# A two-layer graph network on one core: layer two's scaling factors kept on chip and multiplied by VectorE, and the eleventh row's statistics taken for two blocks at once

## The edit

GpSimd's `factors` is gone. A new array `F` holds the factors of all 98 blocks and 11 rows: layer one's reciprocal of the degree is written into its own-row columns (formerly into `rc`, a ring of five), and the numbers of `DISL` go into its draw columns. In layer two VectorE multiplies the draw columns by the gathered column 128 in place (`factors1`), and `scales1` reads `F`. For all blocks of layer two but the first two, the eleventh row's statistics are left to the odd block, where one instruction takes those of both; before, each block had one of its own that read the row twice.

```diff
-        DISL = sb("DISL", [P, DRAWS, NB])
+        F = sb("F", [P, NB, ROWS])
-        factor = sb("factor", [P, max(RING), ROWS])
-        rc = sb("rc", [P, HT, BT])
@@ GpSimd @@
-            def factors(turn, off, n):
-                i, s, _ = place(1, turn, off)
-                for k in range(n):
-                    _, q, uses = place(1, turn, off + k)
-                    pool.wait_ge(x_loaded[q], (uses + len(range(q, NB, RING[0]))) * 16)
-                    pool.sem_inc(idx_seen[1], 1)
-                    pool.wait_ge(gathered[q], landed(1, q, turn, off + k))
-                    pool.sem_inc(idx_seen[1], 1)
-                if not first(i, RING[1]):
-                    pool.wait_ge(scale_made, lots(turn, off) - RING[1] // 2)
-                    pool.sem_inc(idx_seen[1], 1)
-                ...
-                nc.gpsimd.tensor_tensor(factor[:, s:s + n, 0:BT], of_own, of_own, ALU.mult)
-                nc.gpsimd.tensor_tensor(factor[:, s:s + n, BT:ROWS], of_got,
-                                        DISL[:, :, bass.ds(i, n)].rearrange("p k b -> p b k"), ALU.mult
-                                        ).then_inc(factored, 1)
             def step(l, turn, off):
                 ...
-                if l == 1 and together(turn, off + 2):
-                    ...
-                    factors(turn, off + 2, together(turn, off + 2))
@@ ScalarE @@
-                    nc.scalar.copy(DISL[:, :, c], scratch[:, 0:DRAWS, :]).then_inc(s_coded, 1)
+                    nc.scalar.copy(F[:, c, BT:ROWS].rearrange("p n k -> p k n"), scratch[:, 0:DRAWS, :]).then_inc(s_coded, 1)
-                nc.scalar.activation(made(0, off % HR[0])[:, :, D], rc[:, off % HT, :], ACT.Sqrt).then_inc(dis_ready, 1)
+                nc.scalar.activation(made(0, off % HR[0])[:, :, D], F[:, i, 0:BT], ACT.Sqrt).then_inc(dis_ready, 1)
@@ VectorE, stats @@
-                for r in range(0, ROWS, 2):
+                in_twos = l == 1 and not first(i, 2)
+                for r in range(0, ROWS - in_twos, 2):
                     ...
+                if in_twos and off % 2 == 1:
+                    at = (ROWS - 1) * XW
+                    last = V.bn_stats(ST[:, s - 1:s + 1, ROWS - 1, :], X[:, s - 1:s + 1, at:at + D].rearrange("p s c -> p c s"))
                 last.then_inc(st_ready[l], 1)
@@ VectorE @@
+            def factors1(turn, off, n):
+                i, s, _ = place(1, turn, off)
+                if first(i, 1):
+                    dve.wait_ge(s_coded, 2 * TB)
+                of_got = X[:, s:s + n, BT * XW:ROWS * XW].rearrange("p n (k d) -> p n k d", k=DRAWS)[:, :, :, D]
+                V.tensor_tensor(F[:, bass.ds(i, n), BT:ROWS], F[:, bass.ds(i, n), BT:ROWS], of_got, ALU.mult
+                                ).then_inc(factored, 1)
@@ scales1 @@
-                V.tensor_tensor(scale[:, s:s + n, 0:ROWS], rstd[:, s:s + n, 0:ROWS], factor[:, s:s + n, 0:ROWS], ALU.mult
+                V.tensor_tensor(scale[:, s:s + n, 0:ROWS], rstd[:, s:s + n, 0:ROWS], F[:, bass.ds(i, n), :], ALU.mult
                                 ).then_inc(scale_made, 1)
@@ scaled (layer one) @@
-                by = of_half(rc[:, off % HT, :].rearrange(...).to_broadcast([P, BT, P]), g)
+                by = of_half(F[:, i, 0:BT].rearrange(...).to_broadcast([P, BT, P]), g)
@@ inverse_counts (layer one) @@
-                if not first(i, HT):
-                    dve.wait_ge(dis_ready, i - HT + 1)
-                V.reciprocal(rc[:, off % HT, :], summed(off, 1)[:, 1, 2 * P:2 * P + BT]).then_inc(counts_read, 1)
+                V.reciprocal(F[:, i, 0:BT], summed(off, 1)[:, 1, 2 * P:2 * P + BT]).then_inc(counts_read, 1)
@@ VectorE, step1 @@
                     stats(1, turn, off + 3)
                 n = together(turn, off + 2)
+                if n:
+                    factors1(turn, off + 2, n)
                 if there(1, turn, off - 2):
                     finish1(turn, off - 2, 0)
```

More of the change, by code:

```diff
@@ L620, in last_row @@
                 nc.gpsimd.tensor_scalar(h, h, 0.0, None, ALU.max).then_inc(row_ready, 1)
-            def factors(turn, off, n):
-                i, s, _ = place(1, turn, off)
-                for k in range(n):
-                    _, q, uses = place(1, turn, off + k)
-                    pool.wait_ge(x_loaded[q], (uses + len(range(q, NB, RING[0]))) * 16)
-                    pool.sem_inc(idx_seen[1], 1)
-                    pool.wait_ge(gathered[q], landed(1, q, turn, off + k))
-                    pool.sem_inc(idx_seen[1], 1)
-                if not first(i, RING[1]):
-                    pool.wait_ge(scale_made, lots(turn, off) - RING[1] // 2)
-                    pool.sem_inc(idx_seen[1], 1)
-                of_own = X[:, s:s + n, 0:BT * XW].rearrange("p n (j d) -> p n j d", j=BT)[:, :, :, D]
-                of_got = X[:, s:s + n, BT * XW:ROWS * XW].rearrange("p n (k d) -> p n k d", k=DRAWS)[:, :, :, D]
-                nc.gpsimd.tensor_tensor(factor[:, s:s + n, 0:BT], of_own, of_own, ALU.mult)
-                nc.gpsimd.tensor_tensor(factor[:, s:s + n, BT:ROWS], of_got,
-                                        DISL[:, :, bass.ds(i, n)].rearrange("p k b -> p b k"), ALU.mult
-                                        ).then_inc(factored, 1)
             def step(l, turn, off):
@@ L643, in step @@
                     last_row(turn, off + 1)
-                if l == 1 and together(turn, off + 2):
-                    if first(place(1, turn, off + 2)[0], 1):
-                        pool.wait_ge(s_coded, 2 * TB)
-                        pool.sem_inc(idx_seen[1], 1)
-                    factors(turn, off + 2, together(turn, off + 2))
                 if l == 1 and there(l, turn, off + 1) and by_pool(off + 1):
@@ L1408, in scaled @@
                 bank = out0(off, g)[:, :].rearrange("p (a k b) -> p a k b", a=2, k=2)
-                by = of_half(rc[:, off % HT, :].rearrange("p (a b) -> p a b", b=1).to_broadcast([P, BT, P]), g)
+                by = of_half(F[:, i, 0:BT].rearrange("p (a b) -> p a b", b=1).to_broadcast([P, BT, P]), g)
                 V.tensor_tensor(bank, bank, by, ALU.mult).then_inc(n_scaled[g], 1)
```

## The program it belongs to

```python
def _L0(x, edge_index, W_self, b_self, W_neigh, b_neigh):
    row, col = edge_index
    out = x @ W_self.T + b_self
    neigh = x[col] @ W_neigh.T + b_neigh
    agg = segment_sum(neigh, row, num_segments=n)
    count = clip(segment_sum(ones, row, num_segments=n), 1.0, None)[:, None]
    return out + agg / count

def _L1(x, edge_index):
    src, dst = edge_index
    deg = segment_sum(ones, dst, num_segments=n)
    dis = where(deg > 0, deg ** (-0.5), 0.0)
    msgs = x[src] * (dis[src] * dis[dst])[:, None]
    return relu(segment_sum(msgs, dst, num_segments=n))

edge_index = stack([src, dst])
x = x + _L0(maximum(layernorm(x), 0), edge_index, ...)
x = x + _L1(maximum(layernorm(x), 0), edge_index)
```

## Baseline

| what | value |
|---|---|
| time, median of three runs | 1193.75 us |
| the profiled execution's own time | 1191.59 us |
| its span | 1189.8 us |
| TensorE busy, share of span | 851.3 us, 72% |
| VectorE busy | 1045.1 us, 88% |
| ScalarE busy | 1033.9 us, 87% |
| GpSimd busy | 783.7 us, 66% |
| stretch 100 to 600 us (layer one): TensorE, VectorE, ScalarE, GpSimd busy | 491.4, 479.3, 482.3, 337.1 us of 500 |
| stretch 900 to 1000 us (layer two): the same | 44.8, 87.9, 89.2, 77.2 us of 100 |
| DMA share and rate, 900 to 1000 us | 0.86, 267 GB/s |
| granted TensorE clock, layer one and layer two | 1.00 and 0.50 of full speed |
| one two-row statistic of VectorE (L1360), mean | 415 ns, 1176 of them |

### One profiled run, no edit

How to read it: one execution, slowest core, us unless ns; L and a number is a source line. 1 busy time by engine, 2 the same in 40 slices (tenths; PEclk the granted TensorE clock), 3 DMA queues, 4 the chain that set the end, 5 groups by cost and what they waited for, 6 DMA issues and landing times.

```text
span 1189.8 us, 32033 instructions
## 1 busy us (share of the span) xinstructions
PE 851.3 (72%) x10194; PEld 772.0 (65%) x10292; DVE 1045.1 (88%) x2871; ACT 1033.9 (87%) x2679; POOL 783.7 (66%) x1034
## 2 busy tenths in 40 slices
PE   1488999999999999999999952444444444444444
PEld 1378999999999999999899952343343343334343
DVE  6889999999999999999988636888888888888886
ACT  1579999999999999999989926988888988889896
POOL 3735667766767767766656127777777777777771
PEclk6699999999999999999999985555555555555555
DMA  6326666666666766666655244888888888888884
GB/s 207 117 74 182 195 203 194 203 201 193 204 191 201 208 188 203 209 189 202 195 182 180 90 183 126 281 269 274 272 259 268 280 262 266 280 262 265 273 273 185
DMA packets 76797, 252.46 MB, mean 212 GB/s; under 512 B 16114, under 2 KB 16484, under 8 KB 76676
## 3 DMA queue, kind: packets, MB, share of 16 engines
q1 hardware_dynamic: 57412, 210.46, 54.8%
q0 software_dynamic: 19264, 40.48, 13.3%
HBM read 146.50 MB, written 104.37 MB: 211 GB/s over the span
## 4 chain that ended last, share of the span: by engine, by line
PE 32%; POOL 21%; issue 19%; ACT 16%; DVE 8%; POOLq 2%; DMA 1%; SPq 0%; ACTq 0%; DVEq 0%
POOL X L663 17%; ACT work L771 12%; PE p_O L958 11%; PE p_O L946 8%; PE p_T L901 5%; PE p_T L920 4%; DVE ST L1360 3%; ACT area L787 2%; POOL work L600 2%; PE p_T L864 1%; DVE area L1419 1%; POOL factor L636 1%; PE p_O L954 1%; ACT p_T L771 1%; ACT area L795 1%
## 5 line engine op out<-in xcount | busy, mean ns | idle before, releaser
L771 ACT ACTIVATE work<-X,shift,scale 128x128 f32<-128x128 f32 x1231 | 504.0, 486 | 1.8 <-DVE shift L1394 1.8
L1360 DVE BATCH_NORM_STATS2 ST<-X 128x6 f32<-128x256 f32 x1176 | 405.8, 415 | 14.3 <-DMA X<-x_table 7.0
L663 POOL DMA_INDIRECT X<-in_x,IDX x294 | 290.1, 987 | 101.2 <-issue 70.9
L663 POOL DMA_INDIRECT X<-x_table,IDX x294 | 285.6, 971 | 92.8 <-issue 89.9
L1000 PE MATMUL p_O<-work 32*128 32x128 f32 x1600 | 156.2, 436 | 150.2 <-ACT work L771 78.5
L1000 PEld LDWEIGHTS p_O<-work 32*128 32x128 f32 x1600 | 135.3, 323 | 164.2 <-issue 116.8
L1000 PE MATMUL p_T<-work 32*128 32x128 f32 x1536 | 150.0, 436 | 125.5 <-POOL work L604 70.2
L946 PE MATMUL p_O<-wnT,area 128*128 128x128 f32 x1568 | 216.9, 282 | 8.0 <-DVE area L1419 7.8
L1000 PEld LDWEIGHTS p_T<-work 32*128 32x128 f32 x1536 | 130.0, 323 | 138.4 <-issue 118.4
L958 PEld LDWEIGHTS p_O<-wsT,area 128*128 128x128 f32 x1568 | 206.0, 192 | 7.3
L958 PE MATMUL p_O<-wsT,area 128*128 128x128 f32 x1568 | 206.6, 275 | 5.1
(11 more groups left out here) (158 smaller groups left out, 913.8 us busy)
## 6 DMA issues: line engine op xcount, KB each, us to landing
x_table<-area SPq DMA_DIRECT2D x98, 528.0 KB
X<-x_table SPq DMA_DIRECT2D x98, 528.0 KB, 4.6
X<-in_x SPq DMA_DIRECT2D x98, 512.0 KB, 4.2
out_x<-area SPq DMA_DIRECT2D x98, 512.0 KB, 5.5
X<-in_x,IDX POOLq DMA_INDIRECT x294
X<-x_table,IDX POOLq DMA_INDIRECT x294
es<-in_src SPq DMA_DIRECT2D x1, 488.5 KB, 3.6
ed<-in_dst SPq DMA_DIRECT2D x1, 488.5 KB, 4.4
```

The lines of the kernel that those rows point to most:

```text
L663: nc.gpsimd.indirect_dma_start(got(s)[:, k, 0:w], None, table, bass.IndirectOffsetOnAxis(ap=IDX[:, s, k:k + 1], axis=0)).then_inc(gathered ...
L771: last = nc.scalar.activation(o, row(l, s, r), ACT.Relu, bias=shift[:, s, r:r + 1], scale=scale[:, s, r:r + 1])
L1360: last = V.bn_stats(ST[:, s, r:r + 2, :].rearrange("p r k -> p (r k)"), of)
```

## Forecast, written ahead of the run

GpSimd's instruction stream was taken to bound layer two, TensorE layer one; 49 pairs x 0.36 us = 17.6 us less gives 1176 us, range 1168 to 1186 us.

## Timing with the edit

New time over old: 0.9862, so faster.

| what | before | after |
|---|---|---|
| time, median (four runs each) | 1193.22 us | 1177.26 us |
| range of the runs | 1192.63 to 1194.19 us | 1175.01 to 1178.08 us |
| ratio, 95% interval | | 0.9862 (0.9845 to 0.9880) |
| span of the profiled execution | 1189.8 us | 1175.1 us |
| GpSimd's pair of blocks, mean of 45 in layer two | 9.41 us | 9.11 us |

The pair is measured from one row scaling of GpSimd (its `last_row1`) to the next. A long gather is one over 1.1 us; every other pair also has a small copy of indices, and the medians of those pairs are 9.41 and 9.06 us. Before, 45 pairs lie between 739.04 and 1162.32 us, after, between 738.95 and 1148.92 us. Layer one did not move: both kernels begin the count at the same time. The loop gave 423.3 - 410.0 = 13.3 us, and the stretch from its last pair to the end of the span gave 1.3 us more (27.5 and 26.2 us).

The account below looks back on a forecast made before the run.

Parts of the forecast that it names:

- GpSimd's instruction stream: Layer two: bounds the kernel at 9.38 us a pair of blocks, falling to about 9.02 us, and stays the bound.
- The term: Layer two: two small GpSimd instructions leave its stream, 0.36 us a pair, over 49 pairs 17.6 us.
- VectorE's freed wait: Layer two: VectorE's scale no longer waits 0.51 us a pair for the factor; GpSimd stays the bound.
- the other loop: Layer two: the loop between ScalarE and VectorE loses 0.51 us and could run at 8.87 us a pair.
- the rival in which this wait sets the pace: Layer two: the ScalarE and VectorE loop sets the pace, 49 x 0.51 us = 25 us won, 1169 us; no chance given.
- This statistic wins nothing by itself.: Layer two, VectorE: one statistic of 0.415 us less a pair more than pays for the new multiply, without gain by itself.
- The multiplication moved to VectorE: Layer two: the new VectorE multiply, some 0.2 us, goes where VectorE waits for the square roots anyway.
- The DMA queues: If the faster pace meets the DMA queues, at a share of 0.86 already, about half is lost; no chance given.
- The strongest way to slower: Layer two: VectorE's multiply and register-addressed operands cost more than the freed 0.51 us, say 0.2 us a pair, 1204 us; slower 0.04.

## Review

### Why the prediction was right

**What bounds layer two.** The prediction said that GpSimd's instruction stream bounds it, because its gathers waited for nothing but their issuing. This held, and it is the main cause of the gain: the change takes two small multiplications out of GpSimd's stream. Over the same 45 pairs of blocks they took 16.3 us before, 0.36 us a pair, and 0 after, and the pairs together became 13.3 us shorter (423.3 to 410.0 us). With the two multiplications put back for nobody to read, VectorE's part of the change left as it is, the kernel took 1201.0 us instead of 1177.3. In the traces the 45 pairs became 24.0 us longer, 17.6 us of it the multiplications themselves and nearly all of the rest other GpSimd instructions that were held up (next paragraphs).

**The size.** The term was 0.36 us a pair, times 49 pairs, 17.6 us. The term was right, but one was missing: the pairs fell by 0.30 us on average and the kernel by 16.0 us. Of the 16.3 us in 45 pairs, 2.9 us went back because GpSimd's gather instructions became longer (262.0 to 265.0 us for the same 270), and 0.1 us elsewhere in its stream, so that the 13.3 us are accounted for; the end of the kernel gave 1.3 us more, and a last 1.3 us lies between the medians and the profiled executions. The prediction gave no reason for the gathers to change. VectorE is no longer held by the factor, its phase against GpSimd shifts, and now and then a gather instruction starts just after VectorE's select, the one large comparison of two SBUF tensors. Then it takes up to 1.45 us instead of 0.95. Twelve of 251 did so in 380 us, against one of 244 before.

That these stalls come from the select is shown best with the multiplications put back, where they are most frequent (21 long gathers, up to 1.52 us): with the select made of four comparisons that have one SBUF tensor each, 4 were left, none over 1.16 us, and the time fell from 1201.0 to 1189.4 us. In the changed kernel the same edit removed all long gathers but gave 1179.1 us; in its trace the gathers of 45 pairs take 3.6 us less and GpSimd's row scalings 3.1 us more, held behind the four comparisons. So the 2.9 us are counted from the trace, and no run has won them back.

**VectorE's freed wait.** The prediction held that the 0.51 us for which the scale waited on the factor only make the other loop shorter (8.87 us), and do not set the pace. With GpSimd's two multiplications back for nobody, so no wait for the factor, and the select made of four comparisons, the kernel took 1189.4 us against 1192.8 us before, and in the traces its 45 pairs were not shorter (426.1 against 423.3 us). So with GpSimd's old stream a freed VectorE gave 3.4 us, not the 25 us of the rival in which this wait sets the pace; with the select as it was, the kernel was 8.4 us slower than before. The prediction put no price on the freeing, and that is where its missing term lies.

**"This statistic wins nothing by itself."** By itself it is nearly so: in the kernel before, the eleventh row's statistics taken for two blocks at once, with nothing else changed, gave 1190.9 us against 1192.6, a ratio of 0.9989 (0.9979 to 0.9999). But it is not idle in the whole: without it the changed kernel took 1181.6 us, 4.3 us more. The step that failed is the one that called VectorE's time hidden once GpSimd is the bound. VectorE does not set the pace, but its phase decides how many gathers start under a select (20 long ones without the double statistic, 12 with it; 5.5 us of gather time in 45 pairs), and that is GpSimd's time.

**The multiplication moved to VectorE** was put at 0.2 us in time spent waiting. It measured 0.15 us, and in the pair looked at the next instruction starts 0.06 us after it began.

**The DMA queues.** The prediction feared that the faster pace meets queues at a share of 0.86, with half of the gain lost. The share rose to 0.92 and loads landed later (6.2 us after their issue instead of 4.5), but with half of layer two's stores left out, at a share of 0.79, the mean pair was 9.09 us instead of 9.11, and only 1.1 us of the 4.5 us won in the trace came before the end of the layer. So fuller queues did not take half of the gain. That run does not give their price cleanly, since it also moved the stalls: gathers 3.7 us less, row operations of GpSimd 3.7 us more.

**The strongest way to slower**, that the new VectorE work costs more than the wait it frees, did not come: VectorE's busy time fell by 16.8 us.

### What to carry to other kernels

Look first for the engine whose idle time has no releaser but its own issuing: what is taken from its stream counts, here 0.36 us a pair, though its busy share was 77 of 100 us where VectorE's was 88 and ScalarE's 89. Taking away a wait between two engines also takes away the phase it held them in, so after such a change compare the durations of single instructions, not only the waits; a mean that rose by 1% hid twelve gathers that had stood still. Then sum the bounding engine's stream by kind of instruction over the same number of blocks: here a run with fewer long gathers had won almost nothing, because the stalls had moved to another instruction. And a run that puts the removed work back, unread, tells something that undoing the change does not: it separates the work from what had to wait for its result.

### What the runs showed of the hardware that was not expected

A gather instruction of GpSimd (indirect DMA, its indices in SBUF) that starts while VectorE is in a `tensor_tensor` with both inputs in SBUF stands still until that instruction ends. The twelve long ones of the kernel after end 0.80 to 0.83 us after the select's end (one, the first of its pair, 0.92), whatever the select had left to run. A gather alone takes 0.94 to 0.96 us, so it is held at about 0.12 us after its start. A select that starts over 0.1 us after the gather does nothing to it: in the kernel before, 71 gathers had a select begin 0.1 to 0.7 us into them, and none of these took over 0.96 us. GpSimd's row operations (`tensor_scalar`, 128x128) are held in the same way: with the multiplications put back, eight of them took up to 1.07 us instead of 0.44 and 0.54, and with half of the stores left out twelve took up to 1.01 us, each with a select beside it. The statistics and the residual from PSUM, which fill most of VectorE's time, made none of the long ones.

The Trainium skill, page "SBUF — State Buffer", section "Who interferes with whom", says that a VectorE instruction with two SBUF inputs contends with a GpSimd instruction that reads SBUF. The trace agrees: the select that is first holds the gather for all that is left of it. The same section says that the order of issue decides who blocks. The gathers agree; of the row scalings, those that started 0.27 us or more before a select took their usual 0.44 to 0.46 us, but five that started 0.06 to 0.17 us before one still took 0.97 to 1.01 us (in three of the kernels). Whether the starts that the profiler gives for GpSimd are exact to a tenth of a microsecond is not known. The same section infers that `tensor_tensor` leaves the making of descriptors alone. That may be so for their writing, as a gather past its first 0.12 us is not held, but the instruction as a whole was held up to 0.57 us here (1.52 instead of 0.95); that it is its reading of the indices that waits was not tried.

Four 128x128 comparisons of one SBUF tensor with a per-partition scalar took 0.85 to 0.87 us, more than one 128x512 comparison of two tensors (0.63 to 0.68 us), and beside them no gather took over 1.16 us. GpSimd's 128x128 row scaling, though, grew beside them from 448 to 535 ns, so one SBUF tensor instead of two did not keep the two engines apart.
